# Scan inputs copied back into PSUM, reordered last half steps, and single-number variance terms

### What does this kernel compute?

```python
def _s5(x, log_real, imag, B_real, B_imag, C_real, C_imag, D, log_Delta):
    ...
    Bu = x.astype(jnp.complex64) @ B_bar.T
    La = jnp.broadcast_to(Lambda_bar[None, None, :], Bu.shape)
    _, xs = jax.lax.associative_scan(_bin_op, (La, Bu), axis=1)
    ys = jnp.real(xs @ C_tilde.T) + D * x
    return jax.nn.gelu(ys, approximate=False)
...
x = _layernorm(x + y_f + jnp.flip(y_b, axis=1))
w = w_ternary * scale
x = _layernorm(x + jnp.einsum('bsi,oi->bso', x, w))
```

### Which lines change?

In the three last scans ScalarE first copies the waiting input from `v` (SBUF) into the PSUM banks, the two parts swapped as the scan there expects them, and VectorE scans in place there. ScalarE's, VectorE's and GpSimd's lists for the last steps are reordered. One of the last inputs is loaded into the free tile `x_a`. The two-number operations on the variance terms become pairs of one-number operations. The first pair's `scaled` and `high` move ahead in ScalarE's list, from behind step 9 into step 9.

```diff
@@ -222,10 +222,11 @@
 
         x_first = [[sem(f"x_first_{i}_{e}") for e in range(2)] for i in range(2)]
         xa_loaded, xb_loaded = ([sem(f"{n}_loaded_{k}") for k in range(2)] for n in ("xa", "xb"))
+        xc_loaded = sem("xc_loaded")
         x_hi_ready, x_lo_ready, x_used = sem("x_hi_ready"), sem("x_lo_ready"), sem("x_used")
         u_done = sem("u_done")
         in_products, rotated = sem("in_products"), sem("rotated")
-        scanned, out_products = sem("scanned"), sem("out_products")
+        scanned, out_products, put_back = sem("scanned"), sem("out_products"), sem("put_back")
         st_ready, carried = sem("st_ready"), sem("carried")
         st_hi_ready, st_lo_ready = sem("st_hi_ready"), sem("st_lo_ready")
         seeded, y_done, gelu_ready, added = sem("seeded"), sem("y_done"), sem("gelu_ready"), sem("added")
@@ -291,6 +292,18 @@
                 return {0: 2, 2: 3, 6: 4, 8: 5}.get(q)
             return (q + 1) // 2 if q % 2 and q + 1 < NV and (q + 1) // 2 > (LEAD - 1) // 2 + 1 else None
 
+
+        OTHER = NUMBER[TAIL[0]]
+
+        def xb_of(n):
+            return x_a[:, :, :] if n == OTHER else x_b[:, n % 2, :, :]
+
+        def xb_arrived(eng, n):
+            if n == OTHER:
+                eng.wait_ge(xc_loaded, 16)
+            else:
+                eng.wait_ge(xb_loaded[n % 2], 16 * (n // 2 - (n > OTHER and n % 2 == OTHER % 2)))
+
         block = ctx.enter_context(nc.Block())
 
         @block.sync
@@ -310,12 +323,20 @@
                     sp.wait_ge(u_done, 2)
                 if n == 3:
                     sp.wait_ge(x_lo_ready, part(1, 1))
-                if n >= 2:
+                if n == OTHER:
+                    sp.wait_ge(x_lo_ready, part(NB * NK - 1, 1))
+                    sp.dma_start(xb_of(n), x_d[NK * b + c]).then_inc(xc_loaded, 16)
+                    return
+                if n == OTHER + 2:
+
+                    sp.wait_ge(seeded, HB * (n - 3))
+                    sp.wait_ge(added, 2 * (n - 3))
+                elif n >= 2:
 
                     sp.wait_ge(seeded, HB * (n - 1))
                     if opens(SCANNED[n - 2]):
                         sp.wait_ge(added, 2 * (n - 1))
-                sp.dma_start(x_b[:, n % 2, :, :], x_d[NK * b + c]).then_inc(xb_loaded[n % 2], 16)
+                sp.dma_start(xb_of(n), x_d[NK * b + c]).then_inc(xb_loaded[n % 2], 16)
 
             def store(pair):
                 f, half = divmod(pair, 2)
@@ -583,23 +604,36 @@
                 edge = T - 1 if d == F_ else 0
                 nc.scalar.activation(carry[:, d, b % 2, :], st[:, :, edge], ACT.Copy).then_inc(carried, 1)
 
+            def waiting_input(q):
+
+                s = HALVES[q].scan
+
+                act.wait_ge(rotated, NV)
+                act.wait_ge(st_ready, NUMBER[s])
+                nc.scalar.activation(pu[:, scan_banks(q), ::-1, :], v[:, V_SLOT[s], :, :], ACT.Copy)\
+                  .then_inc(put_back, 1)
+
+            def seed(n, h):
+                d = SCANNED[n][2]
+                k, e = h % 2, h // 2
+                if k == 0:
+                    if n < 2:
+                        act.wait_ge(x_first[n][0], 16)
+                        act.wait_ge(x_first[n][1], 16)
+                    else:
+                        xb_arrived(act, n)
+                    if n == 0 and e == 0:
+                        act.wait_ge(primed, 2)
+                        act.wait_ge(out_weights_loaded, 32)
+                    else:
+
+                        act.wait_ge(gelu_ready, 2 * n + e)
+                nc.scalar.activation(py[:, k, :], xb_of(n)[:, h, :], ACT.Identity,
+                                     scale=d_sb[:, d, h:h + 1]).then_inc(seeded, 1)
+
             def seeds(n, e):
-                d = SCANNED[n][2]
-                if n < 2:
-                    act.wait_ge(x_first[n][0], 16)
-                    act.wait_ge(x_first[n][1], 16)
-                else:
-                    act.wait_ge(xb_loaded[n % 2], 16 * (n // 2))
-                if n == 0 and e == 0:
-                    act.wait_ge(primed, 2)
-                    act.wait_ge(out_weights_loaded, 32)
-                else:
-
-                    act.wait_ge(gelu_ready, 2 * n + e)
-                for k in range(2):
-                    h = 2 * e + k
-                    nc.scalar.activation(py[:, k, :], x_b[:, n % 2, h, :], ACT.Identity,
-                                         scale=d_sb[:, d, h:h + 1]).then_inc(seeded, 1)
+                seed(n, 2 * e)
+                seed(n, 2 * e + 1)
 
             def gelu(n, e):
                 s = SCANNED[n]
@@ -687,6 +721,9 @@
                 if splits(q):
                     x_high(splits(q), 0)
                     x_high(splits(q), 1)
+                if q == LEAD - 1:
+                    scaled(PAIRS[LEAD])
+                    high(PAIRS[LEAD])
                 if scan_of(q):
                     states_high(NUMBER[scan_of(q)])
                 if n is not None:
@@ -697,8 +734,6 @@
                     seeds(Y_OF[q + 1], 0)
                 if q == 1:
                     out_weights_high(B_)
-            scaled(PAIRS[LEAD])
-            high(PAIRS[LEAD])
             for q in range(LEAD, TAIL_AT + 1):
                 n = Y_OF[q]
                 if splits(q):
@@ -710,9 +745,15 @@
                     x_high(splits(q), 1)
                 scaled(PAIRS[q + 1])
                 high(PAIRS[q + 1])
-                states_high(n + 1)
+                if q < TAIL_AT:
+                    states_high(n + 1)
                 gelu(n, 1)
-                seeds(n + 1, 0)
+                seed(n + 1, 0)
+                if q == TAIL_AT:
+                    states_high(n + 1)
+                seed(n + 1, 1)
+                if q == TAIL_AT:
+                    waiting_input(q + 1)
                 final(PAIRS[q])
             for q in range(TAIL_AT + 1, ALONE):
                 n = Y_OF[q]
@@ -721,11 +762,13 @@
                 if q > TAIL_AT + 1:
                     final(PAIRS[q - 1])
                 scaled(PAIRS[q + 1])
-                high(PAIRS[q + 1])
                 gelu(n, 1)
                 if scan_of(q):
+                    states_high(n + 1)
                     seeds(n + 1, 0)
-                    states_high(n + 1)
+                high(PAIRS[q + 1])
+                if scan_of(q + 1):
+                    waiting_input(q + 1)
             scaled(PAIRS[ALONE + 1])
             for q in range(ALONE, END + 1):
                 if q < END:
@@ -850,7 +893,7 @@
                 total = g[:, G_SLOT[s[0:2]], h, :]
                 pool.wait_ge(gelu_ready, 2 * n + e + 1)
                 if opens(s):
-                    other = x_b[:, n % 2, h, :]
+                    other = xb_of(n)[:, h, :]
                 else:
                     pool.wait_ge(added, 2 * NUMBER[(s[0], s[1], 1 - s[2])] + e + 1)
                     other = g2[:, e, :, :]
@@ -891,12 +934,13 @@
                 add(n, 0)
                 if splits(q):
                     x_low(splits(q), 1)
-                sum_low(PAIRS[q + 1])
                 if q <= TAIL_AT:
+                    sum_low(PAIRS[q + 1])
                     norm_factors(PAIRS[q])
                 if scan_of(q):
                     states_low(n + 1)
                 if q > TAIL_AT:
+                    sum_low(PAIRS[q + 1])
                     norm_factors(PAIRS[q])
                 add(n, 1)
             for q in range(ALONE, END + 1):
@@ -1013,9 +1057,11 @@
                     dve.wait_ge(carried, NUMBER[before] + 1)
                 if q == 0:
                     dve.wait_ge(decay_ready, 1)
+                if q > TAIL_AT:
+                    dve.wait_ge(put_back, q - TAIL_AT)
                 for k in range(2):
                     z = pu[:, scan_banks(q), 1 - k, :]
-                    xs = z if live(q) else v[:, V_SLOT[s], k, :]
+                    xs = z if live(q) or q > TAIL_AT else v[:, V_SLOT[s], k, :]
                     if d == B_:
                         z, xs = z[:, ::-1], xs[:, ::-1]
                     init = 0.0 if begins else carry[:, d, b % 2, k:k + 1]
@@ -1077,8 +1123,10 @@
                     op = V.bn_aggr(mv_r[:, k, :], stats_r[:, k, :])
                 op.then_inc(r_moments, 1)
                 dve.wait_ge(r_moments, late + 1)
-                V.tensor_scalar(r_var[:, pair % 2, :], mv_r[:, :, 1], EPS, eps_2[:, 0:1], ALU.mult, ALU.add)\
-                 .then_inc(r_term, 1)
+                for k in range(2):
+                    op = V.tensor_scalar(r_var[:, pair % 2, k:k + 1], mv_r[:, k, 1:2], EPS, eps_2[:, 0:1],
+                                         ALU.mult, ALU.add)
+                op.then_inc(r_term, 1)
 
             def tile_stats(pair, k):
                 dve.wait_ge(ff_done, 2 * pair + k + 1)
@@ -1093,10 +1141,11 @@
                 dve.wait_ge(r_term, pair - PAIRS[TAIL_AT])
 
                 dve.wait_ge(shift_ready, pair)
-                V.tensor_scalar(neg_mean[:, :], mv[:, :, 0], -1.0, None, ALU.mult)
```

(12 more changed lines are left out.)

### What does the profiler show before the change?

One profiled execution on the slowest core, in us unless ns is written; L12 is line 12 of the kernel. 1 busy time (PEld: TensorE's weight loads), 2 busy tenths in 40 slices (PEclk: granted clock), 3 DMA queues, 4 the chain that ended last, 5 costly groups with the idle time before them and its releaser, 6 DMA issues.

```text
span 561.9 us, 7081 instructions
## 1 busy us (share of the span) xinstructions
PE 529.2 (94%) x2340; PEld 420.4 (75%) x2340; DVE 462.0 (82%) x662; ACT 395.4 (70%) x633; POOL 448.0 (80%) x263
## 2 busy tenths in 40 slices
PE   9799999969999999999999999999999998788995
PEld 7387877758887888778887888778887886666773
DVE  8969998993889777996889777996878779976696
ACT  3764454577878887778878878877879777477762
POOL 7999675976869787897869788897879868779763
PEclk9989999979999999999999999999999999799999
DMA  8322242521534443332534433332532330431233
GB/s 286 163 77 75 76 139 87 176 84 59 168 114 150 149 146 127 121 125 83 187 114 150 150 130 119 121 124 107 181 119 114 112 113 5 182 113 38 76 112 113
DMA packets 19812, 68.62 MB, mean 122 GB/s; under 512 B 2368, under 2 KB 3392, under 8 KB 15680
## 3 DMA queue, kind: packets, MB, share of 16 engines
q1 hardware_dynamic: 19776, 68.17, 34.7%
HBM read 51.39 MB, written 16.78 MB: 121 GB/s over the span
## 4 chain that ended last, share of the span: by engine, by line
PE 63%; DVE 16%; POOL 9%; ACT 6%; issue 5%; POOLq 0%; ACTq 0%; DVEq 0%
PE py L420 8%; PE py L412 7%; PE py L414 7%; PE pu L382 7%; PE pu L392 7%; PE pu L387 7%; PE pf L458 6%; PE pf L453 6%; PE pf L440 3%; POOL rstd L837 3%; PE pu L376 2%; POOL st_lo L830 2%; DVE pu L1022 2%; POOL s_lo L844 2%; ACT res L668 2%
## 5 line engine op out<-in xcount | busy, mean ns | idle before, releaser
L412 PE MATMUL py<-st_hi,ct_hi 128*128 128x512 f32 x256 | 105.8, 413 | 9.1 <-ACT st_hi L581 5.8
L414 PE MATMUL py<-st_hi,ct_lo 128*128 128x512 f32 x256 | 102.6, 401 | 0.0
L622 ACT ACTIVATE g<-py 128x1024 f32<-128x1024 f32 x64 | 65.1, 1018 | 51.0 <-PE py L420 51.0
L857 POOL TENSOR_TENSOR g<-g 128x1024 f32<-128x1024 f32 x32 | 80.5, 2520 | 24.8 <-ACT g L622 24.7
L857 POOL TENSOR_TENSOR g<-g,x_b 128x1024 f32<-128x1024 f32 x32 | 78.9, 2465 | 18.7 <-ACT g L622 18.7
L844 POOL TENSOR_TENSOR s_lo<-g,s_hi 128x1024 fp32r<-128x1024 f32 x32 | 77.4, 2420 | 16.3 <-ACT s_hi L643 16.3
L830 POOL TENSOR_TENSOR st_lo<-st,st_hi 128x1024 fp32r<-128x1024 f32 x32 | 78.3, 2447 | 15.0 <-ACT st_hi L581 15.0
L994 DVE TENSOR_TENSOR prod<-pu,tab 128x1024 f32<-128x1024 f32 x32 | 39.2, 1224 | 61.4 <-PE pu L392 60.2
L601 ACT ACTIVATE py<-x_b,d_sb 128x512 f32<-128x512 f32 x128 | 83.3, 683 | 6.9 <-DMA x_b<-x_dram 1.0
L420 PE MATMUL py<-st_lo,ct_hi 128*128 128x512 f32 x256 | 71.3, 400 | 1.9 <-POOL st_lo L830 1.9
L581 ACT ACTIVATE st_hi<-st 128x1024 fp32r<-128x1024 f32 x32 | 33.9, 1058 | 50.4 <-PE py L420 47.3
(11 more groups left out here) (146 smaller groups left out, 1102.0 us busy)
## 6 DMA issues: line engine op xcount, KB each, us to landing
x_b<-x_dram SPq DMA_DIRECT2D x30, 1024.0 KB, 5.0
out_dram<-res SPq DMA_DIRECT2D x64, 256.0 KB, 2.1
x_a<-x_dram SPq DMA_DIRECT2D x28, 512.0 KB, 3.8
x_b<-x_dram SPq DMA_DIRECT2D x4, 512.0 KB, 8.0
g<-bt_dram SPq DMA_DIRECT2D x2, 512.0 KB, 5.7
g<-ct_dram SPq DMA_DIRECT2D x1, 1024.0 KB, 8.9
g<-wt_dram SPq DMA_DIRECT2D x1, 1024.0 KB, 11.7
par<-par_dram SPq DMA_DIRECT2D x1, 3.0 KB, 1.6
```

What stands on the lines that cost most here:

```text
L412: nc.tensor.matmul(py[:, k, :], ct_hi[:, 2 * d + c, P * h:P * h + P], st_hi[:, c, :], start=False, stop=False, skip_group_check=True)
L414: nc.tensor.matmul(py[:, k, :], ct_lo[:, 2 * d + c, P * h:P * h + P], st_hi[:, c, :], start=False, stop=False, skip_group_check=True)
L857: nc.gpsimd.tensor_tensor(total, total, other, ALU.add).then_inc(added, 1)
```

### How fast was the old version?

| what | us |
|---|---|
| median of three executions (561.02 to 563.22) | 562.68 |
| profiled execution, its own time | 563.67 |
| its span | 561.9 |
| PE busy | 529.2 (94%) |
| DVE busy | 462.0 (82%) |
| POOL busy | 448.0 (80%) |
| ACT busy | 395.4 (70%) |

### What was predicted before the run?

TensorE was taken to set the pace up to step 31, waits between engines after it, VectorE steps 36 to 41. Gains of 3 + 7.5 + 3 = 13.5 us, less 1.5 for new waits, gave 550.7 us, between 546 and 556.

### Faster or slower?

New time over old: 0.9763, so faster.

The changed kernel takes 549.77 us (548.55 to 550.38), the kernel before, timed beside it, 562.95 us (561.02 to 563.77). The ratio is 0.9763, with a 95% interval of 0.974 to 0.9787: 13.2 us less. The profiled spans are 561.9 us before and 547.6 us after.

What follows compares the result with a forecast made beforehand.

Steps and rivals of the forecast that it cites:

- The first pair scaled sooner: Ahead of step 10: scaling a step sooner lets the transposes run in TensorE's gap; 3 us, next output products still awaiting seeds.
- Steps 32 to 34: Faster scan and variance term, bounded by the GELU ahead, give about 3.5 us in step 32; reordered lists some 4 after.
- The first waiting scan: Step 32: its two parts, 6.78 us before, take 2.47 from PSUM, so 4.3 us come off.
- The variance terms: VectorE, ahead of the first waiting scan and in steps 36 to 41: 1.68 us becomes two overlapping 0.2, 1.4 less.
- Steps 36 to 41: VectorE's 5.3 us a pair loses 1.4; TensorE takes over at about 4.7, so 0.6 a pair, 3 us in all.
- 1.5 us taken off for new waits on GpSimd: Deduction from the summed gain, as GpSimd's list in steps 32 to 34 fills nearly the whole step.
- the middle part: The gain forecast for steps 32 to 34: 7.5 us of the sum.
- The strongest way to slower: Late copies hold scans back 3 us in each of three steps, variance operations keep their duration; 566 us, slower 0.02.
- the first term: The variance term ahead of the first waiting scan, forecast to fall by 1.4 us.

### Why was the prediction right?

The kernel was forecast at 550.7 us and took 549.77, 13.2 us less than before where 12.0 were forecast. The main cause of the gain is that in the last ten steps VectorE and GpSimd no longer hold each other up: with the two-number terms and the scans from SBUF both put back, and all else of the change kept, the kernel took 558.52 us, 8.75 us of the 13.2. The new order of the lists comes second: undone alone it cost 4.5 us (554.29 us). The first pair's scaling comes third: undone alone it cost 1.9 us (551.71 us). The three make 15.2 us, more than the whole. With both kinds of holds back, the rest of the change still leads the kernel before by 562.9 - 558.5 = 4.4 us; less 1.9 for the first pair, the lists are worth some 2.5 us there by my estimate, against 4.5 without holds. So each seems to make the other worth more; the executions of each of these changed kernels lie up to 1.8 us apart, so the sizes are rough. What the load into the free tile gives by itself was not tried; before, one seed waited 1.03 us for its load.

Point by point:

- **The first pair scaled sooner, forecast 3 us.** The mechanism was right: TensorE idled 4.62 us ahead of step 10 and came out of it at a granted clock of 0.72 for the stretch, in part at the lower level of 1.2 GHz. In the two traces it was worth 3.0 us, in the run with this alone undone 1.9. In that run the clock dipped to 0.86 only. The seed that the next products wait for did bound it, as forecast: 2.15 us of idle time stay. That the 3 us came out so well is in part luck. The changed kernel is ahead by 3.28 us at the first output product; the slow products of before raise that to 4.44 us at the first ternary products, and a new wait of 1.31 us for GpSimd's `s_lo` brings it down to 2.88. Neither was in this term of the sum.
- **Steps 32 to 34, forecast 7.5 us, of it 3.5 in the first and about 4 in the next two.** The traces show 8.9 us: 3.7 up to the splitting of the first late states, 3.5 and 1.9 in the next two, with 0.1 us lost again up to step 36. That the GELU ahead would bound the first late step held: the states were ready at 475.05 us and were split at 477.88, right behind that GELU. The order accounts for the 1.9 us from step 33 to 34: with the old lists alone put back that step took 12.89 us (12.87 before, 11.01 after). The one before it took 14.71 us before, 12.89 with the old lists and 11.25 after, so 1.6 of its 3.5 us are the order. The forecast gave two reasons for these two steps: that the split of the states no longer stands behind ScalarE's rounding of the sum, and that GpSimd's 2.4 us for the sum no longer stand ahead of the states' remainder. The first held: with the old lists the split came 3.7 us after the states were ready, behind that rounding, the GELU and the seeds. The second was not the wait: with the old lists GpSimd stood idle 0.92 us ahead of the states' remainder until ScalarE had split the states (0.91 in the kernel before). What was not in the sum: before, TensorE had idled about 3 us ahead of 485.66 us and ran at a granted clock of 0.75 from 480 to 490 us; after, the clock is 1.00 from 460 to 530 us.
- **The first waiting scan, forecast 4.3 us shorter from PSUM.** Measured: 6.78 to 2.45 us. The price was right and its reason was missing. A scan from SBUF is not slow in itself, as the next one took 2.47 us before the change; it and GpSimd's long operations take turns: without the copies the first one took 6.00 us and GpSimd's sums rose from 2.4 to 3.3 us. The copies cost VectorE 0.28 and 0.52 us of waiting, and leaving them out cost the kernel 3.4 us.
- **The variance terms, forecast as 1.4 us a pair, through a smaller size.** This is the step that was wrong in kind and too small. The duration was no work: a two-number `r_var` took 1.98 us beside a GpSimd operation of 2.40 us and 0.23 us when GpSimd's operation was cut to 0.32 us. One-number operations took 0.14 to 0.22 us each time, whatever GpSimd did. And the negated mean, which was left out of the forecast as it was short before, would have been held up to 2.19 us under the new lists, which put GpSimd's long `st_lo` beside it. So the form was worth 5.65 us: 3.6 in the last six steps, 1.9 ahead of them.
- **Steps 36 to 41, forecast 3 us, with TensorE taking over at about 4.7 us a pair.** Measured: 2.4 us, and 4.61 us a pair, down from 5.26.
- **1.5 us taken off for new waits on GpSimd, whose list was said to fill steps 32 to 34.** New waits of that size came, but elsewhere: TensorE waits 1.31 us for `s_lo` in step 10, and in step 32 it waits 1.68 us for `st_lo` where it was 0.31, which uses up the 1.60 us that it no longer waits for a seed just before. From step 33 on it waits for GpSimd nowhere. The 3.0, 8.9 and 2.4 us above contain these waits already, so nothing was left to take off; the total came out close since the middle part was undersized by 1.4 us.
- **The strongest way to slower,** copies that hold the scans back 3 us a step and terms that wait for GpSimd whatever their size, did not come. Half its premise was true, the waiting for GpSimd; it ends with the one-number form. Its 566 us are not worked out: 9 us for three steps, the 3 us of steps 36 to 41 and the 1.4 us of the first term, put on 550.7, make 564.1.

The Trainium skill, SBUF — State Buffer, section Who interferes with whom, says that VectorE and GpSimd share a pair of SBUF ports under an exclusive lock: a VectorE operation in a two-port mode, which `tensor_scalar` can enter, and a GpSimd operation block each other for the whole instruction, and a VectorE operation with two SBUF inputs contends with a GpSimd operation that reads SBUF. This case's traces agree: the held operations end within 0.05 us of GpSimd's, the scan with its factor and its input both in SBUF takes turns, and with the input in PSUM it takes 2.45 us beside the same GpSimd work. The Trainium skill, VectorE: DVE Perf Modes, section What auto-detection actually checks, asks, for the two-port mode, for source and destination in SBUF whose outermost dimensions above one are both even or equal. One number has no such dimension, and the twenty one-number `r_var` operations, at most 0.216 us each, agree; that this is the reason is not shown by a run.

### What carries over to other kernels?

When a tiny VectorE operation shows 1 to 2 us, lay GpSimd's timeline beside it before believing that the operation costs that: if both end together, change its form and not its size. Here one number at a time freed the tiny operations, and an input in PSUM the scan. Whoever reorders GpSimd's list moves these holds to other operations, so the short ones of before have to be looked at again. The terms in steps 10 to 31 kept their two-number form and are held up to 2.34 and 2.45 us there in the changed kernel, and TensorE is still busy 172.37 of 175 us from 125 to 300 us. So I expect that a hold is worth removing only where its engine is on the path; removing these was not tried. When several engines' lists are tuned together, the parts, each undone alone, can sum to more than the whole (15.2 against 13.2 us here).

### What did the runs show of the hardware?

- A two-element `tensor_scalar` in SBUF can be held as long as GpSimd's whole operation: 0.17 us alone, 2.19 us beside `st_lo` of 2.39 us.
- A scan of 128 x 512 from SBUF and GpSimd's sums stretch each other: 6.00 us for two scans instead of 2.45, and 3.3 us for a sum instead of 2.4.
- TensorE's granted clock fell after idle stretches of 4.62 us (0.72 in one run, 0.86 in another), 3.33 us (0.83) and 3.03 us (0.75), and four products of 512 columns then took 1.91 us instead of 1.09. In the changed kernel it stays at 1.00 in stretches with idle times of 2.15 us (step 10) and 1.68 us (step 32).
